# Scale maxima and low-rank splits set behind the tower's own work, and the last projected gathers moved into the second round

## The edit

- The maxima: the bias, the half `lb[1]` of the weighted B and dense chunks 0 and 1 are now reduced at the end of step 3; `lb[0]` stays in step 4; in step 5 only the centring of A stays ahead of `ffn_sum`, and the maxima of A and of dense chunks 2 and 3 follow it. The transpose `turn_max(dmaxp)` goes from the end of step 5 to step 6, behind the turn of the convolution's input.
- The splits: in steps 6, 7 and the next round's step 0, VectorE computes the low half of the feed-forward's input before `dense_scale` and `lora_sum`, and `lora_low` comes after the scans. ScalarE computes `dense_high` after the four SiLUs (steps 6 and 7), or after the last layernorm's rows (step 0 of the next round).
- The gathers: the fourth projected gather (q=3) of tiles 12 to 15 goes from step 7 to step 0 of the second round, behind the rotation; the root of that step's last tile goes ahead of that step's later gathers.

```diff
@@ -66,7 +66,7 @@
 HALVES = {0: ([], [], [0, 1, 2, 3]), 1: ([4, 5], [], [6, 7]), 2: ([8], [], [9, 10, 11]), 3: ([12], [], [13, 14, 15]), 4: ([16], [], [17])}
 BLOCKS = {1: [2, 3], 2: [4, 5], 3: [6, 7], 4: [8]}
 DIRECT = {(0, 5): [8, 9], (0, 6): [10, 11]}
-EARLY_PROJECTED = {5: [0], 6: [1], 7: [2, 3]}
+EARLY_PROJECTED = {(0, 5): [0], (0, 6): [1], (0, 7): [2], (1, 0): [3]}
 PROJECTED_FIRST = range(12, 16)
 COPY_ORDER = [(q, n) for q in (2, 3, 0, 1) for n in range(4)]
 APART = 3 * STEPS
@@ -186,6 +186,7 @@
         t4 = S(88)
         dmax, dmaxp, wpart = S(92, 3), S(96, 3), S(100, 4)
         bmax = S(104, 1)
+        bpart = S(118, 2)
         cm2, sm2 = S(108), S(112)
 
         def pcol(name, n=0, w=1):
@@ -507,14 +508,18 @@
             def body(r):
                 p = r.p
                 for k in range(STEPS):
+                    def first_projected():
+
+                        for q in EARLY_PROJECTED.get((r.n, k), []):
+                            for t in PROJECTED_FIRST:
+                                projected(t, q)
+
                     def gathers(part):
 
                         for t, q in r.early_tokens(k, part):
                             tokens(t, q)
                         if r.first and part == T:
-                            for q in EARLY_PROJECTED.get(k, []):
-                                for t in PROJECTED_FIRST:
-                                    projected(t, q)
+                            first_projected()
                         if part == T and r.n == 1:
                             for t, q in r.gathers(k, E):
                                 if q < 2 and 2 * STEPS <= t < APART:
@@ -534,7 +539,7 @@
                             rstd("i", 1, i_mv, i_ve, i_rs, t, t)
                     if k == 1:
                         for t in r.stats_at(0):
-                            if t % STEPS == STEPS - 1:
+                            if t % STEPS == STEPS - 1 and r.n != 1:
                                 rstd("i", 1, i_mv, i_ve, i_rs, t, t % STEPS)
                     if r.ffn_first(k):
                         rstd("l", TPS, l_mv, l_ve, l_rs, 2 * (p - 1) + k)
@@ -556,6 +561,8 @@
                         nc.gpsimd.tensor_tensor(cxs, cx, sinT[:, L, :], ALU.mult).then_inc(c_rot, 1)
                     for t, q in r.gathers_before_root(k):
                         whole(t, q)
+                    if r.n == 1:
+                        first_projected()
                     if r.end(k):
                         rstd("e", 1, e_mv, e_ve, e_rs, STEPS * (p - 1) + k)
                     if r.first and k == 0:
@@ -574,6 +581,9 @@
                         roots_of_tiles()
                     if r.ffn_first(k + 1) and k == 0:
                         rstd("f", TPS, f_mv, f_ve, f_rs, STEPS * p + k)
+                    if r.n == 1 and k == 0:
+                        for t in r.stats_at(k)[-1:]:
+                            rstd("i", 1, i_mv, i_ve, i_rs, t, t % STEPS)
                     gathers(T)
                     if k > 0:
                         roots_of_tiles()
@@ -671,8 +681,6 @@
                         act.wait_ge(f_zT, uf + 1)
                         after(act, f_f1, 4 * uf)
                         nc.scalar.activation(fzh[:, :], TF[:, :], ACT.Copy, scale=ZUP).then_inc(f_zh, 1)
-                    for i in r.lora_early(k):
-                        dense_high(i)
                     if r.last(k):
 
                         act.wait_ge(l_nm, 2 * (p - 1) + k + 1)
@@ -691,6 +699,9 @@
                             act.wait_ge(e_wo, STEPS * (p - 2) + TPS * (k + 1))
                         nc.scalar.activation(lzh[k][:, :], TC[:, :], ACT.Copy, scale=ZUP).then_inc(l_zh, 1)
 
+                    if k == 0:
+                        for i in r.lora_early(k):
+                            dense_high(i)
                     if r.last(k) and not r.ffn_first(k):
                         last_high()
                     def refill():
@@ -712,6 +723,10 @@
                             after(act, f_f2, uf)
                             nc.scalar.activation(fg[:, c, :], F1[c % 2][:, :], ACT.Silu, bias=b1p[:, FC * Lf + c:FC * Lf + c + 1],
                                                  scale=wds[:, 1:2]).then_inc(f_g, 1)
+                    if k > 0:
+                        for i in r.lora_early(k):
+                            dense_high(i)
+
                     def end_high():
                         act.wait_ge(e_T, tau + 1)
                         after(act, e_mm, 2 * tau - 2)
@@ -979,6 +994,9 @@
                         pe.wait_ge(s_max, 2)
                         turn_max(wmaxp)
                         spread_max(1)
+                    if r.first and k == 6:
+                        pe.wait_ge(s_max, 3)
+                        turn_max(dmaxp)
                     if r.ffn(k) and not r.ffn_first(k) and not (r.first and k == 1):
                         z_ffn()
                     if dense and not r.ffn_first(k):
@@ -1043,9 +1061,6 @@
                     elif dense:
                         end_half(1, 2 if r.ffn_first(k) else 1)
                     set_up(2)
-                    if r.first and k == 5:
-                        pe.wait_ge(s_max, 3)
-                        turn_max(dmaxp)
             rounds(pe, body)
 
 
@@ -1396,23 +1411,28 @@
                         V.scalar_tensor_tensor(out=we[:, v, 1, :], in0=acc, scalar=wsc[:, 0:1], in1=we[:, v, 0, :],
                                                op0=ALU.mult, op1=ALU.subtract).then_inc(s_wlo, 1)
 
-                    def largest_lora_b():
-
-                        dve.wait_ge(s_lb, 16 * KC)
+                    def largest_bias():
+
                         dve.wait_ge(s_bf, 16)
                         chain(V.tensor_reduce(bmax, bias_row, AX.X, ALU.max, apply_absolute_value=True))
-                        for q in range(KC):
-                            chain(V.tensor_scalar(lb[q], lb[q], lw[:, q:q + 1], None, ALU.mult))
-                            chain(V.tensor_reduce(wpart[:, q:q + 1], lb[q], AX.X, ALU.max, apply_absolute_value=True))
-                        chain(V.tensor_tensor(dmaxp[:, 2:3], wpart[:, 0:1], wpart[:, 1:2], ALU.max))
-
-                    def largest_lora_a():
+
+                    def largest_lora_b(q):
+
+                        dve.wait_ge(s_lb, 16 * (KC - q))
+                        chain(V.tensor_scalar(lb[q], lb[q], lw[:, q:q + 1], None, ALU.mult))
+                        chain(V.tensor_reduce(bpart[:, q:q + 1], lb[q], AX.X, ALU.max, apply_absolute_value=True))
+
+                    def centred_lora_a():
 
                         dve.wait_ge(s_lora, 16)
                         for q in range(KC):
                             chain(V.tensor_scalar(la[:, q, 1:VOCAB], la[:, q, 1:VOCAB], la[:, q, 0:1], None, ALU.subtract))
                             chain(V.memset(la[:, q, 0:1], 0.0))
                         V.nop().then_inc(s_lbs, 1)
+
+                    def largest_lora_a():
+
+                        chain(V.tensor_tensor(dmaxp[:, 2:3], bpart[:, 0:1], bpart[:, 1:2], ALU.max))
                         chain(V.tensor_reduce(dmaxp[:, 1:2], la, AX.XY, ALU.max, apply_absolute_value=True))
 
                     def largest_dense(q):
@@ -1441,15 +1461,15 @@
 
                     if end and k == 0:
 
+                        low_halves(True, False)
                         for i in r.lora_early(k):
                             lora_sum(i)
-                        low_halves(True, False)
-                        for i in r.lora_early(k):
-                            lora_low(i)
                         if r.n == 1:
                             ones()
                         if layers:
                             scans()
+                        for i in r.lora_early(k):
+                            lora_low(i)
                         low_halves(False, True)
                         if layers:
                             back()
@@ -1481,15 +1501,16 @@
                             scale(2)
                         if r.first and k == 6:
                             largest_known(2, dmax)
+                        if not r.ffn_first(k):
+                            low_halves(not (r.first and k == 1), True)
+                        if r.first and k == 6:
                             dense_scale()
                         for i in r.lora_early(k):
                             lora_sum(i)
-                        if not r.ffn_first(k):
-                            low_halves(not (r.first and k == 1), True)
+                        if layers:
+                            scans()
                         for i in r.lora_early(k):
                             lora_low(i)
-                        if layers:
-                            scans()
                         if end:
                             end_z()
                         if r.ffn_first(k):
@@ -1511,18 +1532,25 @@
                             for t in r.stats_at(k):
                                 tile_stats(t)
```

(17 more changed lines are left out.)

## The computation

```python
h = b + sum_k Wt[k][ctx[..., k]]                  # 4 gathered rows of 1024 per token (4 contexts)

y = layernorm(h) @ Win.T + bin                    # tower of width 128, 4 layers
for layer in range(4):
    c = silu(layernorm(y, ln1))
    y = y + sconv(c) * sc_lin                     # a complex decaying recurrence along the sequence
    y = y + W2 @ silu(W1 @ layernorm(y, ln2) + b1) + b2
h = h + layernorm(y, lnl) @ Wout.T + bout

z = layernorm(h)
h = h + z @ W.T + bias + sum_e w_e * (z @ A_e.T) @ B_e.T     # 16 low-rank experts of rank 16
```

## Where the time went without the edit

| | before |
|---|---|
| median of 3 runs | 1684.49 us (1680.21 to 1684.54) |
| profiled execution | 1680.73 us, span 1678.9 us |
| busy PE, DVE, ACT, POOL | 90%, 80%, 31%, 56% |
| 199.4 to 226.5 us (step 4): DVE busy, DMA share | 17.51 us of 27.10, 0.99 |
| 226.5 to 262.1 us (step 5) | 27.33 us of 35.60, 1.05 |
| 262.1 to 299.2 us (step 6) | 23.79 us of 37.10, 1.06 |
| 299.2 to 330.2 us (step 7) | 22.22 us of 31.00, 0.94 |
| 330.2 to 364.0 us (second round, step 0) | 28.56 us of 33.80, 0.06 |

### Its profile

How to read it: one execution, slowest core, us unless ns; L and a number is a source line. 1 busy time by engine, 2 the same in 40 slices (tenths; PEclk the granted TensorE clock), 3 DMA queues, 4 the chain that set the end, 5 groups by cost and what they waited for, 6 DMA issues and landing times.

```text
span 1678.9 us, 21317 instructions
## 1 busy us (share of the span) xinstructions
PE 1517.4 (90%) x6963; PEld 785.9 (47%) x6963; DVE 1341.5 (80%) x3224; ACT 528.3 (31%) x714; POOL 941.0 (56%) x973
## 2 busy tenths in 40 slices
PE   3478867879999999999999999999999999999999
PEld 3344443434544455445544554455545544455444
DVE  7545477688888888998899888988898899888443
ACT  3212242242333333343333333333333333222200
POOL 5724465757886666676666666666756674222100
PEclk9789978979999999999999999999999999999999
DMA  9995999816786677757775778577847782000001
GB/s 227 225 293 178 283 255 293 243 27 124 139 146 113 119 156 144 133 100 154 140 146 104 143 141 159 100 145 142 157 91 148 140 165 54 26 26 26 32 38 51
DMA packets 84910, 231.82 MB, mean 138 GB/s; under 512 B 9016, under 2 KB 21568, under 8 KB 83904
## 3 DMA queue, kind: packets, MB, share of 16 engines
q0 software_dynamic: 41472, 147.87, 49.8%
q1 hardware_dynamic: 41600, 79.45, 13.1%
q10 hardware_dynamic: 1728, 3.15, 0.5%
HBM read 192.68 MB, written 54.55 MB: 147 GB/s over the span
## 4 chain that ended last, share of the span: by engine, by line
PE 55%; DVE 13%; POOL 11%; DMA 10%; issue 7%; ACT 3%; SPq 0%; POOLq 0%; DVEq 0%; ACTq 0%
PE FO L932 9%; PE FO L933 9%; PE FO L934 9%; PE TF L950 8%; POOL G L439 3%; DMA G<-comb_hi,idx_hi 3%; DMA G<-tok_wt,idx_sb 2%; PE FW L756 2%; PE TF L756 2%; PE TC L756 2%; DMA G<-tok_w 2%; ACT fg L713 2%; PE FO L807 2%; PE F1a L853 2%; POOL conv L555 2%
## 5 line engine op out<-in xcount | busy, mean ns | idle before, releaser
L932 PE MATMUL FO<-we,ezT 128*128 128x512 f16 x1024 | 389.3, 380 | 0.0
L933 PE MATMUL FO<-we,ezT 128*128 128x512 f16 x1024 | 389.2, 380 | 0.0
L934 PE MATMUL FO<-we,ezT 128*128 128x512 f16 x1024 | 389.0, 380 | 0.0
L950 PE MATMUL TF<-fg,w 128*128 128x512 f32 x512 | 241.6, 594 | 0.0
L439 POOL DMA_INDIRECT G<-comb_hi,idx_hi x96 | 155.6, 1621 | 59.1 <-DMA G<-comb_hi,idx_hi 32.3
L659 ACT ACTIVATE conv<-TC,par 128x512 f32<-128x512 f32 x64 | 49.8, 777 | 423.7 <-PE TC L756 423.7
L1369 DVE TENSOR_TENSOR_SCAN conv<-sm,conv 128x512 f32<-128x512 f32 x128 | 174.6, 1405 | 10.1 <-POOL conv L555 9.9
L439 POOL DMA_INDIRECT G<-comb_lo,idx_sb x80 | 138.4, 1730 | 78.0 <-DMA G<-comb_lo,idx_sb 38.0
L439 POOL DMA_INDIRECT G<-tok_wt,idx_sb x80 | 131.9, 1649 | 52.9 <-DMA G<-tok_wt,idx_sb 37.6
L713 ACT ACTIVATE fg<-F1a,b1p,sm 128x512 f32<-128x512 f32 x128 | 99.5, 778 | 184.2 <-PE F1a L855 183.8
L934 PEld LDWEIGHTS FO<-we,ezT 128*128 128x128 f16 x1024 | 100.4, 98 | 121.4 <-issue 1.1
(11 more groups left out here) (234 smaller groups left out, 2934.4 us busy)
## 6 DMA issues: line engine op xcount, KB each, us to landing
out<-AR SPq DMA_DIRECT2D x58, 256.0 KB, 4.6
out<-oh SPq DMA_DIRECT2D x58, 256.0 KB, 4.5
we<-tok_w SPq DMA_DIRECT2D x8, 1024.0 KB, 16.4
G<-tok_w SPq DMA_DIRECT2D x8, 1024.0 KB, 16.0
comb_hi<-tok_wt SPq DMA_DIRECT2D x8, 1024.0 KB, 28.1
comb_lo<-tok_wt SPq DMA_DIRECT2D x8, 1024.0 KB, 31.2
we<-ffn_wt SPq DMA_DIRECT2D x4, 1024.0 KB, 7.9
ptab<-AR SPq DMA_DIRECT2D x8, 256.0 KB, 9.6
```

The source lines that it names most:

```text
L932: mm(FO[:, o], zh, we[:, v, 0, o], start=v == 0, stop=False)
L933: mm(FO[:, o], zh, we[:, v, 1, o], start=False, stop=False)
L934: last = mm(FO[:, o], zl, we[:, v, 0, o], start=False, stop=v == VC - 1)
L950: return mm(TF[:, :], w2[:, Lf, c, :], fg[:, c, :], start=c == 0, stop=c == FC - 1)
```

## Expected

Between 190 and 365 us one step's chain through VectorE, ScalarE and TensorE, with set-up work on VectorE in it, was taken as the bound. -5.5 + 1.3 - 2.4 - 3 = -9.6 us from 1684.5 gives 1675 us, range 1667 to 1683.

## Timing with the edit

The edit hardly moved the run time (-0.49%).

| | before | after |
|---|---|---|
| median of 18 runs | 1684.43 us (1680.21 to 1690.15) | 1676.28 us (1669.3 to 1679.57) |
| ratio, 95% interval | 1 | 0.9951 (0.9942 to 0.9959) |
| profiled execution, span | 1678.9 us | 1675.3 us |

The account below looks back on a forecast made before the run.

Parts of the forecast that it names:

- the first 9.8 us: Maxima's 5.8 us plus step 6's 4 us; part given back at step 7, 3 to 8 us counted as kept.
- What is won in the first rounds stays won: Seven later rounds: they keep their length, so what is won between 190 and 365 us should stay won.
- -5.8 us: Steps 4 and 5: maxima moved take 3.2 and 4.6 us off; 2 us show ahead of step 4's statistics.
- the 7.8 us: Maxima now ahead of step 4's statistics, where TensorE's table products until 209.5 us let only 2 us show.
- GpSimd's 5.5 us to spare before step 6's root: Before step 6's root: GpSimd's spare time of 5.5 us is just enough for the maxima's 5.8 us gain.
- about 4 us: Step 6: of TensorE's 6.1 us idle for the feed-forward's low half, behind scale and two sums, about 4 us go.
- +1.3 us: Step 7: the later high halves delay the next low-rank product, +1.3 us.
- -2.4 us: Second round, step 0: the root no longer waits behind four gathers, -2.4 us.
- -3 us: Second round, step 0: TensorE's 5.45 us wait for the last layernorm's rows loses most of two `dense_high`, -3 us.
- The way to a slower kernel: Steps 4 to 7: gathers' landings don't move, step 4 shows more of 7.8 us; about 1687 us; slower: 0.05.

## Looking back

### Why the prediction was right, and where its terms were off

The prediction was 1675.0 us with a range of 1667 to 1683 us; measured were 1676.28 us, 8.2 us less than before where 9.6 us were forecast.

**The main cause.** One stretch of about 240 us, from the first round's step 3 to the second round's step 3, became 8 us shorter (the mean of two executions of the kernel before is 241.2 us, the one execution of the changed kernel has 232.95 us), because set-up work no longer stands in the in-order programs of VectorE, ScalarE and GpSimd ahead of what TensorE needs next. With each part moved alone, with each pair and with all three, the ratios add up: the new order of the low-rank splits is worth 4.3 us, the later projected gathers 2.1 us, the moved maxima 1.8 us, each uncertain by about 1.3 us by an estimate from the intervals of the ratios. The clearest single row is TensorE's wait ahead of step 6's feed-forward, 6.09 us before and 1.21 us after.

**How near the total is, is partly luck.** The forecast's single gains add up to 13.9 us. It kept 5.5 of the first 9.8 us, a discount of 4.3 us whose size was a guess, put down to GpSimd's gathers. Much of what was lost was lost elsewhere, as the next points show: in step 4, in a wait for a load, and in the second round's step 0.

**What is won in the first rounds stays won: right, as far as it is seen.** From the second round's step 3 to the eighth round's step 7, nine executions with and without the parts took 1120.1 to 1121.4 us. The tenth, the changed kernel's, took 1124.8 us; one execution doesn't tell whether that is its rule.

**The maxima, "-5.8 us": mis-sized, and the largest miss.** 1.8 us were measured. Two terms of the sum failed.
- Step 4 was to gain 1.2 us (3.2 us of maxima taken out, 2 us of the 7.8 us put ahead of it showing). It gained nothing: steps 3 and 4 took 57.1 to 58.9 us in the four executions with the maxima moved, and 57.9 to 58.5 us in the five without. The 2 us that were to show do show, as TensorE's waits of 1.35 and 0.75 us for its inputs. What the sum put at nothing is the clock behind them: in all four the feed-forward then starts at its lower level (starts 0.43 us apart instead of 0.22 us, 1.2 instead of 2.4 GHz) and takes 7.3 to 8.9 us, where it took 6.4 us in the five others. With the maxima of dense chunks 0 and 1 left out of step 3, the feed-forward ran at the higher level and the two steps took 54.76 us.
- Step 5 was to gain 4.6 us. It took 30.6 us in two of the executions with the maxima moved, 5 us less, but 32.9 and 34.7 us in the two others, in which VectorE waited 2.62 and 4.76 us for the load of A. No such wait is in the five executions without the move; one of 2.61 us is in the changed kernel with the maxima of dense chunks 0 and 1 left out. That load is issued only when the projected table's rows have landed: 67.2 to 67.8 us after step 3's start in the executions without the move, 69.5 to 72.6 us in the others. The waits of the four have a mean of 1.8 us, and the mean of step 5 is 32.2 us with the move and 35.0 us without, so 2.8 us of the 4.6 us are left, with nothing from step 4. That the load is the cause is read from rows; no kernel was run in which A could be loaded earlier.

The Trainium skill, in "DMA: Bandwidth & Descriptors", section "Issuing engines are not separate DMA queues", states that transfers from the scalar, sync and gpsimd engines run on the same 16 DMA engines and interleave. The traces are in line with it: the DMA share in step 5, where GpSimd's gathers run beside the load of A, is 1.05 before and 1.04 after, and the same 1 MB took 5.6 us to land before, 7.5 us after, and 8.8 and 10.4 us in the two pairs in which VectorE waited for it.

**GpSimd's 5.5 us to spare before step 6's root are just enough: right.** After the change it waits 1.82 us there for VectorE, so it doesn't hold VectorE up.

**Step 6 gains "about 4 us", and part of it is given back because GpSimd comes late to step 7's root: right in kind.** The four executions with the splits moved have a mean step 6 of 34.4 us, the five without 37.6 us, so 3.2 us. TensorE starts the feed-forward 5.5 us earlier, but then waits for the low part ahead of the next low-rank product (1.89 us in the changed kernel's trace, 0.71 us with the splits moved alone), since the high part now comes behind the SiLUs. GpSimd does gate step 7's root: VectorE waits 2.43 us for it in the changed kernel, after a gather that waited 6.25 us for the one before, and 2.0 and 2.3 us with the splits moved alone and with the splits and the gathers moved, but only 0.85 us with the maxima and the splits moved.

**Step 7 loses "+1.3 us" because the later high halves delay the next low-rank product: right in kind, the size by luck.** It took 31.1 us in all five executions without the splits and 31.8, 31.8 and 32.1 us in three with them, where TensorE waits 0.71 us ahead of that product: +0.7 to +1.0 us. Only the changed kernel's 33.5 us brings the mean to +1.2 us, and there the feed-forward starts at the lower level of the clock (0.61 us for the first matmul instead of 0.39 us).

**The second round's step 0, "-2.4 us" for the root and "-3 us" for the last layernorm's rows: the sum nearly right, its two terms not.** The step took 32.56 instead of 37.06 us, 4.5 of the 5.4 us forecast. The waits named did go: the 2.44 us wait for the root is gone with the gathers moved, and TensorE's wait for the layernorm's rows fell by 3.2 us with the splits moved. But the second brought almost nothing. From that turn of the rows to the next step, TensorE took 21.8 us before, 25.0 us with the splits moved alone and 23.8 us in the changed kernel, in which 1.42 us are a wait for a SiLU behind the two `dense_high`. Over the four pairs of kernels that differ in the splits alone, the splits shorten step 0 by 0.6 us in the mean, and moved alone not at all (37.9 us against 37.1 and 37.5 us). The gathers shorten it by 4.3 us in the mean, more than forecast: with the root of the step's last tile ahead of the later gathers, a second wait of VectorE, 1.30 us, went too. Some of that is lost in step 1 (18.6 us with the gathers moved, 17.9 us without), and timed, the gathers moved alone brought 2.4 us.

**The way to a slower kernel didn't come.** It was that the gathers land when they did, so that step 7 starts when it did, for about 1687 us. The gathers' waits stayed (6.79 and 6.25 us), but they moved with the work that issues them: counted from the start of step 3, step 7 began 7.0 us earlier (123.71 instead of 130.76 us) in the changed kernel, and 2.2 us earlier with the maxima and the splits moved.

**What stays open.** One execution of each kernel weighs the parts otherwise than the timed runs: the same differences of the summed stretch give 1.9 us for the splits, 4.0 us for the gathers and 2.1 us for the maxima. The sum, 8.0 us, agrees, but the four differences behind a mean lie far apart (2.5 us longer to 5.7 us shorter for the splits). The timed means are the better evidence; of the splits' 4.3 us the rows explain only about 2 us. Nor does one execution of the changed kernel settle the whole: it lost 4 us behind the stretch and had won 2.1 us ahead of it, each against the kernel before's mean, and both may be chance.

### What to carry to other kernels

In an in-order engine, ask of every piece of set-up work which other engine's input stands behind it; here a 0.7 us operation that TensorE waits for, put ahead of some 5 us of scale and sums, belongs to the part that brought half of the gain. Work moved to where an engine seems hidden is free only until TensorE has to wait for it: here two waits of 1.35 and 0.75 us were followed each time by the lower clock, which cost 0.9 to 2.5 us more. And a step made shorter can meet a load that used to land in time. A wait that is gone from a row isn't yet time won: the 3.2 us taken from one wait in the second round's step 0 came back almost whole before the next step began. With differences of half a per cent, weigh the parts with timed runs and look into the traces only for the mechanism, since one execution differs from the next by several microseconds in the same stretch.

### What the runs showed of the hardware that was not expected

In the second round's step 2, after TensorE had been idle for 2.4 us before one set of transposes and for 0.5 to 0.8 us before the next, the dense product starts with a number of matmuls at the lower clock (0.63 us each, starts 0.43 us apart) that differs between executions with the same order of work there: 3 and 11 in the two traces of the kernel before, 11 and 11 with the gathers moved alone and with the maxima and gathers moved, 4 in the changed kernel, 0 with the splits and gathers moved. Each costs about 0.21 us, and the step takes 22.5 us with none, 23.6 us with 3 and 25.4 to 25.5 us with 11.

The Trainium skill, in "TensorE: Matmul & The Clock Gate", Part 1, says that the throttled clock is the default and that activity releases it, and that the number of slow matmuls at a kernel's start varies from run to run. These traces agree, and show the same at one place in mid-kernel, with 0 to 11.
